# Selective scan: a pair's sums over the states in two steps, with a product of 128 columns of zeros in each step

### What is the reference?

```
def step(hst, inputs):
    ut, dt, bt, ct = inputs
    dA = jnp.exp(dt[..., None] * A)
    hst = hst * dA + (dt * ut)[..., None] * bt[:, :, None, :]
    y = jnp.einsum('bkdn,bkn->bkd', hst, ct)
    return (hst, y)
_, ys = jax.lax.scan(step, h0, (us, ds, bs, cs))
```

### What was edited?

For each pair of units the four products of 512 columns become eight of 256: the first half of the columns in the step in which all was done before, the second half in the next step, after which `reduced` is signalled. In each of the two steps TensorE also multiplies a full 128x128 tile of selectors by 128 columns of zeros, and adds the result into the open bank of the sums; that leaves the sums as they were. The tile of zeros is written once at the start of each scan.

```diff
+ACTIVE = 128
...
+        QUARTER = H // 2
...
+        nought = ph.sb("nought", [P, ACTIVE])
...
                 g.memset(state[:], 0.0).then_inc(zeroed, 1)
+                g.memset(nought[:], 0.0).then_inc(zeroed, 1)
...
-                def reduce(r, u):
+                def keep_busy(n):
+                    nc.tensor.matmul(p_y[n % 2][:, 0:ACTIVE], ssel[:, 0, :], nought[:], start=False, stop=False)
+
+                def reduce(r, u, part):
                     n = u // EIGHT
-                    if u % EIGHT == 0:
+                    cols = slice(part * QUARTER, (part + 1) * QUARTER)
+                    if u % EIGHT == 0 and part == 0:
 
                         t.wait_ge(y_ready, nth(r * (ROUND // EIGHT), n - 1) + ONE)
+                    opens = u % EIGHT == 0 and part == 0
                     t.wait_ge(hc_ready, r * ROUND + (u + PAIR) + ONE)
+                    if not opens:
+                        keep_busy(n)
                     for half in range(2):
                         for v in range(u, u + PAIR):
                             _, j, i = unit(v % UNITS)
                             at = half * 64 + j % 2 * QUAD
-                            last = nc.tensor.matmul(p_y[n % 2][at:at + QUAD, :], rsel[:, i, :],
-                                                    hc[:, v % HC_SLOTS, half * H:(half + 1) * H],
-                                                    start=(v % EIGHT < PAIR), stop=(v % EIGHT >= EIGHT - PAIR))
-                    last.then_inc(reduced, 1)
+                            last = nc.tensor.matmul(p_y[n % 2][at:at + QUAD, cols], rsel[:, i, :],
+                                                    hc[:, v % HC_SLOTS, half * H + part * QUARTER:half * H + (part + 1) * QUARTER],
+                                                    start=(v % EIGHT < PAIR and part == 0), stop=(v % EIGHT >= EIGHT - PAIR and part == 1))
+                    if part == 1:
+                        last.then_inc(reduced, 1)
+                    if opens:
+                        keep_busy(n)
...
-                        if u % PAIR == 1 and (u >= SUM_LAG or not first):
-
-                            reduce(r, u - SUM_LAG)
+                        if u >= SUM_LAG or not first:
+
+                            if u % PAIR == 1:
+                                reduce(r, u - SUM_LAG, 0)
+                            else:
+                                reduce(r, u - SUM_LAG - 1, 1)
```

More of the change, by code:

```diff
@@ L1648, in _ @@
                 constants_of(0, 0)
-                a.wait_ge(zeroed, 1 + ONE)
+                a.wait_ge(zeroed, 2 + ONE)
                 for u in range(TRIO):
@@ L1716, in _ @@
                 t.wait_ge(consts, 48 + ONE)
+                t.wait_ge(zeroed, 2 + ONE)
                 t.wait_ge(first_loaded, FIRST_LOADS + ONE)
@@ L1724, in _ @@
                 rounds(ROUNDS - 1, False, True)
+                reduce(ROUNDS - 1, ROUND - SUM_LAG - 1, 1)
                 for u in range(ROUND - SUM_LAG + 1, ROUND, PAIR):
-                    reduce(ROUNDS - 1, u)
+                    for part in range(2):
+                        reduce(ROUNDS - 1, u, part)
             @block.vector
@@ L1766, in _ @@
                 nc.vector.memset(ends[:, :, SCAN_CHUNKS - 1, UNITS], 0.0).then_inc(carry_set, 1)
-                d.wait_ge(zeroed, 1 + ONE)
+                d.wait_ge(zeroed, 2 + ONE)
                 rounds(0, True)
```

### What did one profiled run look like?

How to read it: one execution, slowest core, us unless ns; L and a number is a source line. 1 busy time by engine, 2 the same in 40 slices (tenths; PEclk the granted TensorE clock), 3 DMA queues, 4 the chain that set the end, 5 groups by cost and what they waited for, 6 DMA issues and landing times. The chain is left out here.

```text
span 28206.8 us, 327689 instructions
## 1 busy us (share of the span) xinstructions
PE 22971.4 (81%) x97488; PEld 6672.3 (24%) x97488; DVE 24975.6 (89%) x15875; ACT 14569.4 (52%) x20114; POOL 22942.4 (81%) x10240
## 2 busy tenths in 40 slices
PE   8988888888577888888888888888875888888885
PEld 3322222222232222222233222222212322222222
DVE  2489999999569999999976899999996699999997
ACT  1265555555267555555514555555552655555552
POOL 0179999999047999999971899999980599999992
PEclk9988888888767888888868888888887788888887
DMA  2342222221454221222276312222226622221224
GB/s 87 108 134 49 45 44 49 49 46 36 159 202 155 49 47 42 49 49 46 43 241 227 111 42 49 49 46 43 49 66 215 209 43 46 49 49 41 48 49 147
DMA packets 1121159, 2332.72 MB, mean 83 GB/s; under 512 B 98406, under 2 KB 609346, under 8 KB 1110716
## 3 DMA queue, kind: packets, MB, share of 16 engines
q1 hardware_dynamic: 1117572, 2308.66, 30.1%
q10 hardware_dynamic: 1728, 1.70, 0.0%
HBM read 1329.40 MB, written 980.58 MB: 82 GB/s over the span
## 5 line engine op out<-in xcount | busy, mean ns | idle before, releaser
L1576 POOL TENSOR_TENSOR scan_hc<-scan_bc,scan_h 128x1024 f32<-128x1024 f32 x6912 | 16114.2, 2376 | 125.9 <-DVE scan_h L1753 124.8
L1753 DVE TENSOR_TENSOR_SCAN scan_h<-scan_da,scan_state,scan_dbu 128x1024 f32<-128x1024 f32 x6912 | 15993.9, 2339 | 152.1 <-ACT scan_da L1630 144.1
L1667 PE MATMUL scan_da<-scan_dd,scan_ssel 32*128 32x512 f32 x27648 | 9110.1, 745 | 3004.3 <-DVE scan_h L1753 2769.2
L1630 ACT ACTIVATE scan_da<-scan_da,scan_a_cur 128x1024 f32<-128x1024 f32 x6912 | 7516.4, 1087 | 7740.6 <-PE scan_da L1667 7735.6
L1667 PE MATMUL scan_p_du<-scan_dd,scan_ssel 32*128 32x512 f32 x27648 | 9208.7, 745 | 442.6 <-DVE scan_dbu L1740 171.7
L1740 DVE TENSOR_TENSOR scan_dbu<-scan_p_du,scan_bc 128x1024 f32<-128x1024 f32 x4608 | 5564.6, 1208 | 380.5 <-PE scan_p_du L1667 341.8
L1562 POOL TENSOR_TENSOR scan_dbu<-scan_bc,scan_dus 128x1024 f32<-128x1024 f32 x2304 | 5477.4, 2377 | 61.3 <-ACT scan_dus L1604 59.9
L1667 PEld LDWEIGHTS scan_da<-scan_dd,scan_ssel 32*128 32x128 f32 x27648 | 2452.3, 217 | 10305.3 <-DVE scan_h L1753 8711.5
L1684 PE MATMUL scan_p_y<-scan_hc,scan_rsel 128*32 128x512 f32 x27648 | 4784.9, 773 | 14.9 <-POOL scan_hc L1576 14.4
L1667 PEld LDWEIGHTS scan_p_du<-scan_dd,scan_ssel 32*128 32x128 f32 x27648 | 2415.1, 211 | 3518.3 <-DVE scan_dbu L1740 2945.5
L1609 ACT ACTIVATE scan_state<-scan_h,scan_a_cur 128x1 f32<-128x1 f32 x6912 | 2023.5, 293 | 1580.2 <-DVE scan_h L1753 1469.6
(11 more groups left out here) (222 smaller groups left out, 13255.4 us busy)
## 6 DMA issues: line engine op xcount, KB each, us to landing
scan_bc<-bc_d SPq DMA_DIRECT2D x576, 512.0 KB, 12.0
du_d<-prep_useq SPq DMA_DIRECT2D x384, 576.0 KB, 3.9
delta_d<-prep_delta SPq DMA_DIRECT2D x384, 576.0 KB, 4.4
y_d<-scan_y SPq DMA_DIRECT2D x576, 384.0 KB, 5.2
scan_dd<-delta_d SPq DMA_DIRECT2D x1136, 192.0 KB, 4.8
scan_dd<-du_d SPq DMA_DIRECT2D x1136, 192.0 KB, 6.6
fin_y<-y_d SPq DMA_DIRECT2D x288, 576.0 KB, 5.6
xs_d<-proj_xs_o SPq DMA_DIRECT2D x96, 588.0 KB, 3.3
```

The source lines that it names most:

```text
L1576: nc.gpsimd.tensor_tensor(hc[:, u % HC_SLOTS, :], c, h[:, u % H_SLOTS, :], ALU.mult).then_inc(hc_ready, 1)
L1630: nc.scalar.activation(da[u % DELTA_BANKS][:], da[u % DELTA_BANKS][:], ACT.Exp, scale=a_cur[:, slot(u)[0], u % UNITS:u % UNITS + 1]).then_ ...
L1667: return nc.tensor.matmul(dst[:, half * H:(half + 1) * H], ssel[rows, i, :], dd[rows, s, m, j, :], start=True, stop=True)
L1753: nc.vector.tensor_tensor_scan(h[:, v % H_SLOTS, :], da[v % DELTA_BANKS][:], dbu[:, v % DBU_SLOTS, :], state[:, v % UNITS:v % UNITS + 1], ...
```

### How fast was the old version?

| what | value |
|---|---|
| median of three runs | 28189.0 us |
| profiled execution | 28208.6 us |
| its span | 28206.8 us |
| PE busy in the span | 22971.4 us, 81% |
| DVE busy | 24975.6 us, 89% |
| ACT busy | 14569.4 us, 52% |
| POOL busy | 22942.4 us, 81% |

### Faster or slower?

About level: a run takes 0.28% less time than it did.

With the change the kernel takes 28107.6 us, the median of ten runs (28075.1 to 28139.1), against 28187.9 us for the kernel before in the same comparison: a ratio of 0.9972 with a 95% interval of 0.9964 to 0.9981. It is 0.28% faster. The profiled execution took 28128.8 us, its span 28127.0 us, at a granted clock of 0.938 of the span where the kernel before had 0.841.

A forecast was written before the change was run, and what follows sets the result against it. The prediction took GpSimd to set the pace within a scan. A recovery of perhaps 0 to 40 us was expected to cancel against TensorE's added instructions and later-signalled sums, giving no change: 28180 us, range 28090 to 28380 us.

The forecast's parts named there:

- likeliest case: Whole kernel: no change, 28180 us; chance of staying within 0.2% is 0.58, of faster 0.2.
- GpSimd sets the pace within a scan: In a scan: GpSimd busy 796.91 of 800 us, its operations back to back, their number and size untouched by the change.
- The work added, 0.3 to 0.4 us a unit: TensorE, with the split: one more 128-column product a step, 0.34 us as a quarter of a pair's 1.38 us.
- the room that was reckoned with: TensorE in a scan: 0.49 us of idle time a unit, which the added work fits tightly at clock 0.87.
- The clock will rise: TensorE in a scan: clock expected to rise from 0.87, with shorter gaps and even sums; old work shrinks, room grows.
- VectorE may wait a little less for the exponentials: VectorE in a scan: perhaps slightly shorter waits for exponentials, but VectorE does not set the pace; no size given.
- What can be won is at most GpSimd's idle time: GpSimd in the scans: 124.8 us behind the recurrence and 59.9 us behind the copies, 185 us or 0.66% in all.
- the part at the turns: GpSimd's idle time at the turn of a round: a better clock recovers little of it, perhaps 0 to 40 us.
- more instructions and the later signal of the sums: TensorE's queue: more instructions and sums signalled a step later, costs expected to cancel the gain.
- The strongest way to the slower side: TensorE: clock does not rise, 3.2 us a unit instead of 3.08; some 800 us at worst, likelier about 28400 us; slower 0.22.

### Why was the prediction right in its range and wrong in its likeliest case?

**The main cause.** The kernel is 0.28% faster (28107.6 us against 28187.9 us) because the sums of a pair are spread over two steps of TensorE. With that alone, and no product of zeros, it is 0.30% faster (28094.0 against 28178.8 us; ratio 0.9970, 0.9959 to 0.9981). With the sums cut the same way but left in one step it is as before (ratio 1.0003). Before, TensorE's steps were uneven: 1.06 us of sums in one at the full clock, or 1.94 us at the lower one, and none in the next. TensorE paused for over 0.8 us 84 times from 3800 to 4600 us, and its clock fell between its two levels, 2.4 and 1.2 GHz, 304 times in 4600 us. With the split alone there are 18 pauses and 115 falls. The timeline of TensorE in the kernel before shows such a pause, and behind it the spreads of delta (da) and delta*u (p_du), which take 1.22 us a part where they take 0.70 us at the full clock:

```profile
4204.86 1.13 PE L1667 MATMUL scan_p_du<-scan_dd,scan_ssel 32*128 32x512 f32 x4
4207.11 1.22 PE L1667 MATMUL scan_da<-scan_dd,scan_ssel 32*128 32x512 f32 x2 [1.13 <-DVE scan_h L1753]
4207.21 1.22 PE L1667 MATMUL scan_p_du<-scan_dd,scan_ssel 32*128 32x512 f32 x2
...
4209.22 1.56 PE L1684 MATMUL scan_p_y<-scan_hc,scan_rsel 128*32 128x512 f32 x8
4210.71 0.70 PE L1667 MATMUL scan_da<-scan_dd,scan_ssel 32*128 32x512 f32 x2
```

In the kernel after, the product of zeros and half the sums stand where the pause was:

```profile
4205.49 1.13 PE L1671 MATMUL scan_p_du<-scan_dd,scan_ssel 32*128 32x512 f32 x4
4206.55 0.49 PE L1679 MATMUL scan_p_y<-scan_nought,scan_ssel 128*128 128x128 f32 x2
4206.97 0.64 PE L1695 MATMUL scan_p_y<-scan_hc,scan_rsel 128*32 128x256 f32 x8
4207.75 0.70 PE L1671 MATMUL scan_da<-scan_dd,scan_ssel 32*128 32x512 f32 x2
```

The Trainium skill, page "TensorE: Matmul & The Clock Gate", section "What's actually happening", says that the low clock is the default and that activity releases it; by that rule, fewer and shorter pauses mean a higher clock, and the traces agree for the change (0.87 to 1.00 from 3800 to 4600 us). But filled pauses alone did not do it: with zeros only in the empty steps the pauses over 0.8 us went from 84 to 21, the clock stayed at 0.87, and the kernel took 28520.9 us, 1.1% more than before.

**How that became time.** With TensorE on time, VectorE gets ahead of GpSimd: before a recurrence it waited 144.1 us for the exponentials in the kernel before, 6.7 us with the change and 16.1 us with the split alone. At the end of a round GpSimd is 7.27 us behind the recurrence and not 4.65 us. At each turn of a round, where the loops jump back, TensorE pauses for almost 3 us (2.88 us before, 2.70 us after at the turn shown) and VectorE stands still for about 4 us, before and after; GpSimd now works through that from its store of finished states. Its lateness in the first 40 operations of a round fell from 76.1 to 2.2 us over the four scans, and what it waits for the recurrence from 124.8 to 34.3 us. That GpSimd's distance behind the recurrence is what counts is shown by the change with three slots for the states h in place of four: same clock, same TensorE work, 4.38 us behind, and the gain shrank from 0.28% to 0.07% (ratio 0.9993, 0.9983 to 1.0003). There GpSimd lost 56.5 us at the turns again, some 22 us of it behind the recurrence and some 34 us behind TensorE's sums, which free the slots of hc. That the turns cost is seen in the kernel before with rounds of 12 chunks in place of 4, so that no loop of TensorE jumps back within a scan, but only in part: it gained 33 us.

**Step by step.**

- GpSimd sets the pace within a scan, and the change does not touch it: right. 260 units passed in 800 us against 259, and the time from one GpSimd start to the next stayed at 2.31 us (a mean of 2.3083 and 2.3103 us). Over 9216 operations that difference gives back about 18 us.
- The work added, 0.3 to 0.4 us a unit, taken as a quarter of a pair's sums: too small. The products of zeros were busy for 127.2 us in 260 units, 0.49 us each, at the full clock, and the next product started 0.42 us behind their start (4206.55 to 4206.97 us above). TensorE's busy time rose by less, from 677.41 us with the split alone to 752.55 us, 0.29 us a unit, because at the higher clock the other products became shorter. At 0.49 us a unit they would have filled all the room that was reckoned with, and the rise of the clock made the room.
- The clock will rise, since TensorE has shorter gaps and the sums are spread evenly: right, from 0.87 to 1.00. The split alone brings 0.93, zeros beside it the rest, and zeros without the split bring nothing (0.86 and 0.87).
- VectorE may wait a little less for the exponentials, and nothing hangs on it: the wait all but went (144.1 to 6.7 us), and time did hang on it, as it let VectorE get ahead.
- What can be won is at most GpSimd's idle time, 185 us or 0.66%: right as a bound.
- That of the part at the turns little is recovered, 0 to 40 us: this is the main step that failed. It took the stall at a turn as a loss that TensorE's clock can only shorten. The stall stayed nearly as long as it was (3.63 us at the turn shown, 4.04 us before), and 74 of the 76 us behind it went all the same, since a queue of finished states in front of GpSimd hid it. The trace of the kernel before had the sign of it: VectorE waited for exponentials and never for GpSimd, so its slots were not full.
- That more instructions and the later signal of the sums cancel the gain: not so. GpSimd waited 5.5 us for the sums in the whole span.
- The strongest way to the slower side, where the clock does not rise and the added products do not fit: it did not happen with the split, and it did without it. With both products of zeros in the step of the whole sums the kernel took 29194.9 us, 3.5% more, at a clock of 0.86.

That 28107.6 us lies inside the stated range, 28090 to 28380 us, is owed to the width of the range below its likeliest value of 28180 us. The sum had a recovery of at most 40 us set against costs, and the time fell by 80 us.

**What stays open.** The split shortens the long step and raises the clock (0.87 to 0.93) at once, and no run has the one without the other; which of the two keeps the exponentials on time is not shown. The split with zeros has a clock of 1.00 and a ratio of 0.9972, without them 0.93 and 0.9970. So zeros and higher clock together are worth nothing measurable beside the split; what the clock from 0.93 to 1.00 is worth without the added products, no run shows.

### What carries over to other kernels?

When two engines run at nearly the same pace, look at how far the faster is ahead: where it waits for the slower one, the slots between them are full, and where it waits for a third engine, as here for the exponentials, they are not, and a stall upstream can go through. A small gain in regularity upstream can then fill the store and hide stalls that it does not shorten. In an engine that serves others in order, try half of a batch in each of two waits in place of the whole in one; here that was the whole gain. Where a batch stands also counts: the same sums moved from in front of an instruction that has to wait anyway (the spread of delta) to behind it made this kernel 24% slower.

### What did the runs show of the hardware that was not expected?

GpSimd's recorded durations grew with no change of its pace. The same operation has a mean of 2344 ns before, 2557 ns with the split alone and 3071 ns with the change, while the starts stay 2.31 us apart. The group by line of the kernel with the split alone, 3800 to 4600 us:

```profile
L1579 POOL TENSOR_TENSOR scan_hc<-scan_bc,scan_h 128x1024 f32<-128x1024 f32 x261 | 624.1, 2557 | 0.0
```

By the Trainium skill, page "Perfetto Trace Analysis", section "GPSIMD Engine Instruction", a recorded span of GpSimd is unreliable and the spacing of starts is to be taken; the traces agree, with 3.03 us recorded from 4205.17 us on and the next start at 4207.47 us. Whoever reads 800.00 of 800 us busy for GpSimd after the change should know that part of it is this overlap.

The order of TensorE's products alone moved its clock far. With the sums behind the spread of delta (da) and not in front of it the granted clock was 0.65 from 3800 to 4600 us, where it was 0.87, and the kernel 24% slower, though TensorE's work was that of before. A product of da then took a mean of 981 ns where it took 741 ns. It may be that the longer waits lower the clock and the lower clock lengthens the waits in turn; no run here separates the two.
